# Input rows loaded by group, the opening barrier removed, and keys of raw context projected first in the last layer

**Trace summary.** The page is one execution under the profiler, slowest core; times in us unless marked ns, Lnnn a source line. Parts: engine busy times, 40 slices in busy tenths (PEclk is TensorE's granted clock), DMA queues, the critical chain, the costliest instruction groups (busy, mean ns, idle before and its releaser), DMA issues. The chain is left out here.

```text
span 1498.9 us, 34284 instructions
## 1 busy us (share of the span) xinstructions
PE 1303.9 (87%) x13938; PEld 1060.6 (71%) x13938; DVE 673.5 (45%) x1410; ACT 621.7 (41%) x1444; POOL 399.8 (27%) x517
## 2 busy tenths in 40 slices
PE   3899999974399999997578759999999999868997
PEld 1566666653389999995366647888888888656665
DVE  3576777763321000003265145645545454335666
ACT  1444544420245444552222115555546555425442
POOL 5223335155100000003270024343424333142200
PEclk9999999985699999998777669999999999989999
DMA  9900000011589999994510000000000000000000
GB/s 347 406 3 2 2 2 2 2 40 46 183 287 329 324 325 331 329 325 122 207 30 2 2 1 1 2 2 1 1 2 1 2 2 1 1 1 2 16 16 30
DMA packets 83324, 139.67 MB, mean 93 GB/s; under 512 B 5344, under 2 KB 63712, under 8 KB 83040
## 3 DMA queue, kind: packets, MB, share of 16 engines
q1 hardware_dynamic: 78816, 128.07, 24.3%
q0 software_dynamic: 3072, 8.39, 1.6%
q10 hardware_dynamic: 1280, 1.01, 0.2%
HBM read 108.36 MB, written 29.10 MB: 92 GB/s over the span
## 5 line engine op out<-in xcount | busy, mean ns | idle before, releaser
L1344 ACT ACTIVATE w_ca<-scores,fc1b 128x128 f32<-128x128 f32 x312 | 113.9, 368 | 138.6 <-PE scores L1300 118.6
L873 ACT ACTIVATE reg<-scores 128x1024 f32<-128x1024 f32 x96 | 93.0, 1021 | 153.3 <-PE scores L663 147.0
L1300 PEld LDWEIGHTS scores<-reg 128*128 128x128 f32 x1248 | 147.3, 194 | 4.6 <-issue 2.6
L1300 PE MATMUL scores<-reg 128*128 128x128 f32 x1248 | 147.7, 277 | 2.1 <-issue 1.1
L943 DVE TENSOR_REDUCE reg<-scores 128x8 f32<-128x1024 f32 x96 | 113.0, 1219 | 66.7 <-PE scores L653 62.0
L1310 PE MATMUL bank<-reg,w_ca 128*128 128x256 f32 x624 | 141.1, 379 | 0.3 <-DVE small L1358 0.3
L2042 ACT ACTIVATE reg<-reg,mx 128x128 f32<-128x128 f32 x256 | 99.2, 389 | 83.1 <-DVE mx L2222 82.8
L1310 PEld LDWEIGHTS bank<-reg,w_ca 128*128 128x128 f32 x624 | 115.6, 190 | 14.5 <-DVE small L1358 0.3
L1367 DVE TENSOR_TENSOR reg<-bank,reg 128x256 f32<-128x256 f32 x39 | 16.6, 425 | 240.1 <-PE bank L1310 227.9
L2131 POOL TENSOR_TENSOR reg<-reg,rden 128x512 f32<-128x512 f32 x64 | 66.7, 1042 | 211.4 <-DVE rden L2227 211.3
L1958 PE MATMUL scores<-reg 128*128 128x128 f32 x1024 | 122.4, 279 | 0.5 <-ACT reg L2065 0.5
(11 more groups left out here) (258 smaller groups left out, 2293.9 us busy)
## 6 DMA issues: line engine op xcount, KB each, us to landing
reg<-in_fc SPq DMA_DIRECT2D x78, 1024.0 KB, 7.2
expert_rows<-reg SPq DMA_DIRECT2D x36, 480.0 KB, 14.7
reg<-expert_rows SPq DMA_DIRECT2D x39, 128.0 KB, 5.8
expert_rows<-reg SPq DMA_DIRECT2D x39, 128.0 KB, 6.6
xres<-in_x SPq DMA_DIRECT2D x1, 2048.0 KB, 12.0
ctxr<-in_ctx SPq DMA_DIRECT2D x1, 2048.0 KB, 8.2
w_l<-in_w_l SPq DMA_DIRECT2D x2, 1024.0 KB, 11.8
out<-xres SPq DMA_DIRECT2D x8, 256.0 KB, 3.0
```

What stands on the lines that cost most here:

```text
L873: ins = nc.scalar.activation(PT2[:, t % 2, 2 * half:2 * half + 2, :, :, :].rearrange("p r s c q -> p (r s c q)"), scores4[:, 2 * half:2 * ...
L1300: ins = nc.tensor.matmul(S[n % 4][:, 0:P], up_w8[j % 2][:, c, f * P:(f + 1) * P], xbT[:, j % 2, c, :], start=(c == 0), stop=(c == C - 1))
L1344: nc.scalar.activation(h1[:, j % 2, f, :], S[n % 4][:, 0:P], ACT.Gelu, bias=fc1b[:, bass.ds(e * FC + f, 1)]).then_inc(M["fc1_free"], 1)
```

**Old kernel.**

- time, median of 3 runs: 1503.37 us (1501.27 to 1503.64)
- the profiled execution: 1500.63 us, its span 1498.9 us
- TensorE busy: 1303.9 us, 87% of the span
- VectorE, ScalarE, GpSimd busy: 673.5, 621.7, 399.8 us
- opening barrier, to the first statistics: 13.87 us after the start
- first statistics of the last layer: 1329.18 us

**Task.**

```python
# layer 0 (first part): self-attention, then cross-attention to the normed context, then experts
q = _ln(latents, sa_ln_g, sa_ln_b)
x = latents + _mha(q, q, sa_in_w, sa_in_b, sa_out_w, sa_out_b)
...
# layer 3: queries from normed x, keys and values from the context as it is
xn = layer_norm(x, ln_gamma, ln_beta)
q = xn @ bit_quant(Wq).T + bq
k = context @ bit_quant(Wk).T + bk
v = context @ bit_quant(Wv).T + bv
scores = jnp.einsum('bqhd,bkhd->bhqk', q, k) * SCALE
probs = jax.nn.softmax(scores, axis=-1)
out = jnp.einsum('bhqk,bhkd->bqhd', probs, v).reshape(B, T, C)
return residual + (out @ bit_quant(Wo).T + bo)
```

**Change tried.** The block ahead of the first stage and its barrier are gone. Its loads and constants move into the first block of `attention`: x is loaded in four parts, one for each group, with the first weights behind part 0, and each engine waits for the constants and small tables itself. In both calls the rows of group 0 are centred by VectorE, after the bias constants, in place of GpSimd. The clearing of the padded values is split in two halves. In the last layer, whose keys come from the raw context, group 0 is done by a sequence of its own, `raw_group`: the context is turned first, the keys projected, then x turned, the values, and the queries. The product that gives the value bias (`value_bias`) then comes behind this sequence and no longer ahead of it; VectorE waits for it before it takes the statistics of group 1.

```diff
@@ -204,6 +204,7 @@
 
         ld = {n: sem("ld_" + n) for n in ("x", "ctx", "small", "sa", "ca", "l1", "l3", "l2", "zeros", "mask", "fc2b")}
         stored = sem("stored")
+        ld_x = [sem(f"ld_x{g}") for g in range(B // GB)]
         ld_pick = [sem(f"ld_pick{b}") for b in range(B)]
         up_in = [sem("up_in0"), sem("up_in1")]
         rows_in = [sem("rows_in0"), sem("rows_in1")]
@@ -276,35 +277,36 @@
         assert ZN * ZEROS * P == SROWS * D
         assert ZN <= GB * D
         zeros = view(17408, [ZN])
-        with nc.Block(no_gpsimd_drain=True) as block:
-            @block.sync
-            def _(sp):
-                sp.dma_start(xres[:], A["x"].rearrange("b p d -> p b d")).then_inc(ld["x"], 16)
-                sp.dma_start(w_sa[:], A["w_sa"].rearrange("(c p) n -> p c n", p=P)).then_inc(ld["sa"], 16)
-
-            @block.scalar
-            def _(act):
-                for t, n in ((cols, "cols"), (rows, "rows"), (fc1b, "fc1b"), (rb, "rb"), (sbias, "sbias"),
-                             (rope, "rope"), (shape_c, "shape_c")):
-                    act.dma_start(t[:], A[n]).then_inc(ld["small"], 16)
-                act.dma_start(rw[:], A["rw"].rearrange("(c p) e -> p c e", p=P)).then_inc(ld["small"], 16)
-                act.wait_ge(ld["small"], 16 * 8)
-
-            @block.gpsimd
-            def _(pool):
-                nc.gpsimd.memset(ident[:], 0.0).then_inc(M["const"], 1)
-                nc.gpsimd.memset(ones[:], 1.0)
-                nc.gpsimd.memset(nhalf[:], -0.5)
-                nc.gpsimd.memset(zeros, 0.0)
-                nc.gpsimd.memset(ones_half[:, 0, 0:DH], 0.0)
-                nc.gpsimd.memset(ones_half[:, 0, DH:2 * DH], 1.0)
-                nc.gpsimd.memset(ones_half[:, 1, 0:DH], 1.0)
-                nc.gpsimd.memset(ones_half[:, 1, DH:2 * DH], 0.0)
-                pool.wait_ge(M["const"], 1)
-                nc.gpsimd.affine_select(out=ident[:], in_=ident[:], compare_op=ALU.not_equal, fill=1.0, base=0,
-                                        pattern=[[-1, P]], channel_multiplier=1)
-
-        end_turn()
+        N_CONST = 9
+
+        def first_rows(sp):
+
+            for g in range(G):
+                sp.dma_start(xres[:, g * GB:(g + 1) * GB, :], A["x"].rearrange("b p d -> p b d")[:, g * GB:(g + 1) * GB, :])\
+                    .then_inc(ld_x[g], 16)
+                if g == 0:
+                    sp.dma_start(w_sa[:], A["w_sa"].rearrange("(c p) n -> p c n", p=P)).then_inc(ld["sa"], 16)
+
+        def small_loads(act):
+
+            for t, n in ((cols, "cols"), (shape_c, "shape_c"), (rows, "rows"), (fc1b, "fc1b"), (rb, "rb"), (sbias, "sbias"),
+                         (rope, "rope")):
+                act.dma_start(t[:], A[n]).then_inc(ld["small"], 16)
+            act.dma_start(rw[:], A["rw"].rearrange("(c p) e -> p c e", p=P)).then_inc(ld["small"], 16)
+
+        def make_constants(pool):
+
+            nc.gpsimd.memset(ident[:], 0.0).then_inc(M["const"], 1)
+            nc.gpsimd.memset(ones[:], 1.0).then_inc(M["const"], 1)
+            nc.gpsimd.memset(nhalf[:], -0.5).then_inc(M["const"], 1)
+            pool.wait_ge(M["const"], 3)
+            nc.gpsimd.affine_select(out=ident[:], in_=ident[:], compare_op=ALU.not_equal, fill=1.0, base=0,
+                                    pattern=[[-1, P]], channel_multiplier=1).then_inc(M["const"], 1)
+            nc.gpsimd.memset(ones_half[:, 0, 0:DH], 0.0).then_inc(M["const"], 1)
+            nc.gpsimd.memset(ones_half[:, 0, DH:2 * DH], 1.0).then_inc(M["const"], 1)
+            nc.gpsimd.memset(ones_half[:, 1, 0:DH], 1.0).then_inc(M["const"], 1)
+            nc.gpsimd.memset(ones_half[:, 1, DH:2 * DH], 0.0).then_inc(M["const"], 1)
+            nc.gpsimd.memset(zeros, 0.0).then_inc(M["const"], 1)
 
         def load_the_rest(sp):
 
@@ -312,6 +314,7 @@
             for n, t in (("ca", w_ca), ("l1", w_l1), ("l3", w_l3)):
                 sp.dma_start(t[:], A["w_" + n].rearrange("(c p) n -> p c n", p=P)).then_inc(ld[n], 16)
 
+            sp.wait_ge(M["const"], N_CONST)
             for k in range(ZEROS):
                 sp.dma_start(xs_dram.rearrange("(p r) d -> p (r d)", p=P)[:, k * ZN:(k + 1) * ZN], zeros)\
                     .then_inc(ld["zeros"], 16)
@@ -549,6 +552,12 @@
             in_a, in_b, in_c = [], [], []
             for t in range(-5, END):
                 g, phase = group_at(t)
+                if g == 0 and stage_of(0)["kv"] == "raw":
+                    if phase == 0:
+                        in_a += [("hc0", 0), ("k0", 0), ("k1", 0), ("hx0", 0)]
+                        in_b += [("hc1", 0), ("hx1", 0), ("v0", 0), ("q1", 0)]
+                        in_c += [("v1", 0), ("q0", 0)]
+                    continue
                 if g < NG and phase == 0:
                     in_a.append(("hx0", g))
                     in_b.append(("hx1", g))
@@ -616,6 +625,9 @@
             def rows_of(r):
                 return slice(32 * r, 32 * r + 32)
 
+            raw_first = stage_of(0)["kv"] == "raw"
+            first_program = not cross(0)
+
             with nc.Block(no_gpsimd_drain=True) as block:
                 @block.tensor
                 def _(pe):
@@ -710,10 +722,32 @@
                                                    start=(c == 0), stop=(c == C - 1))
                         ins.then_inc(done, 1)
 
-                    value_bias(0, banks[4], M["row_full"])
+                    def raw_group():
+                        turn_ctx("hc0", 0)
+                        turn_ctx("hc1", 0)
+                        await_moved(pe, ("hc0", 0))
+                        await_moved(pe, ("hc1", 0))
+                        project("k0", 0, D, cT_a)
+                        project("k1", 0, D + P, cT_a)
+                        turn("hx0", 0, x_rows, M["hx_ok"], GB)
+                        turn("hx1", 0, x_rows, M["hx_ok"], GB)
+                        values("v0", 0)
+                        values("v1", 0)
+                        await_moved(pe, ("hx0", 0))
+                        await_moved(pe, ("hx1", 0))
+                        project("q0", 0, 0, hT_a)
+                        project("q1", 0, P, hT_a)
+
+                    if first_program:
+                        pe.wait_ge(M["const"], N_CONST)
+                    if not raw_first:
+                        value_bias(0, banks[4], M["row_full"])
 
                     for t in range(-5, END):
-                        g, phase = group_at(t)
+                        if raw_first and t == -5:
+                            raw_group()
+                            value_bias(0, banks[4], M["row_full"])
+                        g, phase = group_at(t) if t >= -1 or not raw_first else (NG, 0)
                         if 0 <= t + 1 < N:
                             if (t + 1) % GB == 0:
                                 for n in ("q0", "q1", "k0", "k1"):
@@ -835,9 +869,27 @@
                         nc.scalar.activation(pairs, bank[:, :].rearrange("p (n s d) -> p n s d", s=2, d=DH), ACT.Copy)\
                             .then_inc(free((name, g)), 1)
 
+                    if first_program:
+                        small_loads(act)
+                        act.wait_ge(ld["small"], 16 * 8)
                     act.wait_ge(M["bias_ok"], 2 * len(stages))
+                    def raw_group():
+                        normed("hc0", 0)
+                        normed("hc1", 0)
+                        keys("k0", 0)
+                        keys("k1", 0)
+                        normed("hx0", 0)
+                        normed("hx1", 0)
+                        act.wait_ge(M["pad_ok"], 1)
+                        padded_values("v0", 0)
+                        padded_values("v1", 0)
+                        queries("q0", 0)
+                        queries("q1", 0)
+
                     for t in range(-5, END):
-                        g, phase = group_at(t - 1)
+                        if raw_first and t == -5:
+                            raw_group()
+                        g, phase = group_at(t - 1) if t >= 0 or not raw_first else (NG, 0)
                         if t > -5 and g < NG:
                             if phase == 0:
                                 normed("hx1", g)
@@ -846,14 +898,14 @@
                             if phase == 2 and cross(g):
                                 queries("q1", g)
                             if phase == 3:
-                                if g == 0:
-                                    act.wait_ge(M["pad_ok"], 1)
+                                if g < 2:
+                                    act.wait_ge(M["pad_ok"], g + 1)
                                 padded_values("v0", g)
                             if phase == 1:
                                 queries("q0", g)
                             if phase == 3:
                                 padded_values("v1", g)
-                        g, phase = group_at(t)
+                        g, phase = group_at(t) if t >= -1 or not raw_first else (NG, 0)
```

(22 more changed lines are left out.)

**After the run.** Change in run time: +0.7%.

| | before | with the change |
|---|---|---|
| time, median of 10 runs | 1502.32 us (1500.04 to 1503.64) | 1513.55 us (1506.43 to 1519.64) |
| ratio | | 1.007, 95% interval 1.0049 to 1.009 |
| span of the profiled execution | 1498.9 us | 1505.3 us |
| first maxima of layer 0 | 42.66 us | 35.86 us |
| first statistics of the last layer | 1329.18 us | 1321.91 us |

The first maxima are VectorE's first reduction of the scores, those of batch 0; from then on the layer is in its steady stage. The change makes the kernel slower: the medians lie 11.2 us apart, and the excess of the ratio over 1, times 1502.3, is 10.5 us, with 7.4 to 13.5 as its interval. The profiled execution itself (1507.18 us) lies at the low end of these runs, so its span is 6.4 us over the one before and not 10.5.

The account below looks back on a forecast made before the run. The prediction took TensorE to bound the steady stages, so that only the readiness of each attention call's first group counts. It summed 1503.4 - 5.4 (opening) + 9.5 (last layer) = 1507.5 us, range 1500 to 1512.

Parts of the forecast that it names:

- a later last layer: Start of the last layer: first maxima move from 1353.77 to about 1363 us, a loss of 9 to 10.
- the lower clock of TensorE: Last layer's new sequence: would end later than about 1351 us if TensorE's clock is low; no size given.
- The opening: Start of layer 0: constants at 13 us, turning of x at about 17.2 instead of 22.56, a gain of 5.4.
- The serial sequence: Last layer's start: chain through few banks, from bias constants at about 1332.4 to its end at about 1351 us.
- Two keys with their moves: In the last layer's new sequence: two key projections sharing a bank, with their moves, counted at 6.8 us.
- the values with their last move: In the last layer's new sequence, after x is turned and moved: the values, counted at 4 us.
- The hold behind the value bias: Last layer, after the sequence: value bias and group 1's statistics, sums and centring, estimated 10 us, delay VectorE's first maxima.
- The sum: Whole kernel: 1503.4 us less 5.4 for the opening plus 9.5 for the last layer, giving 1507.5 us.

**Why the prediction was wrong.**

The prediction was 1507.5 us with a range of 1500 to 1512: slower, by a sooner opening less a later last layer. The direction was right, and so were the waits that it named; the measured 1513.55 us lies above the range. The step that failed is the length of the new sequence at the start of the last layer (context turned, keys, x turned, values, queries). It was counted at 18.6 us from the bias constants to its end and took 24.7. Its products were priced at the rate of a dense stretch, and the lower clock of TensorE, named in passing, had no term in the sum.

**Main cause of the loss.** The kernel went from 1502.32 to 1513.55 us because the new order of the last layer costs about 19 us, more than the rest of the change gains: with the old order put back, and all else as changed, the kernel took 1494.91 us, ratio 0.9943 against 1.007 with the change. The larger part is the value bias. This small product moved behind the whole first group on TensorE, and VectorE takes the statistics of group 1 only after it. GpSimd then adds the bias rows, forms the deviations and centres group 1 (4.86 us). VectorE's next statistics, those of group 2, wait for this centring, and only behind them come the maxima of batch 0. The scores of batch 0 were started at 1351.65 us and read at 1361.73. With the value bias alone put ahead of the sequence the kernel took 1501.12 us, ratio 0.9983, and the last layer came from its first statistics to its first maxima in 28.9 us in place of 39.8; with the old order it took 20.9. So 10.9 of these 18.9 us hang on the place of one product, and 8.0 on the sequence.

**The opening: right in kind, a little too small.** The prediction said that the small tables, and not the barrier, hold the first constants, at about 13 us, and that turning of x starts at 17.2. It was 12.88 and 16.39, so turning gained 6.2 us against 5.4 forecast, and the first maxima of layer 0 came 6.8 us earlier. The four-part load of x helps only as far as the statistics: they are done by 7.3 us and VectorE then waits 5.61 us for a table of 8 KB.

**The serial sequence: the step that failed.** The prediction saw that the two key projections share a bank, so that each waits for ScalarE to move the one before it out, and counted 18.6 us from the bias constants to the end of the sequence (its terms add up to 18.8). It took 24.7 (1325.2 to 1349.9). The difference lies in the rates. It took a projection at 1.9 us from the kernel before, where four ran without a gap. In the sequence TensorE waits between its jobs (3.4 us before the first projection, 1.5 after each), the mean granted clock from the first statistics to the end of the sequence was 0.70 (1.00 is 2.4 GHz, 0.50 is 1.2 GHz), it was 0.50 while the first key projection ran, and the two key projections took 3.75 and 3.50 us, the values 6.71 where they took 3.62 before. Two keys with their moves came to 10.3 us against 6.8 forecast, the values with their last move to 7.4 against 4. These two terms are the miss. With TensorE kept busy, as told next, the way from the first statistics to the end of the sequence took 21.7 us, and the forecast for it was 1351 - 1329.2 = 21.8: what the forecast lacked is the clock.

The trace of the kernel before had both rates. In its last layer, while TensorE came out of its waits, 8 turns took 1.97 us and the mean granted clock of 1328 to 1343 us was 0.66; behind the projections and the scores 8 such turns took 1.10:

```profile
1337.83 1.97 PE L629 MATMUL bank<-ident,reg 128*128 128x128 f32 x8 [4.08 <-POOL reg L898]
...
1353.63 1.10 PE L629 MATMUL bank<-ident,reg 128*128 128x128 f32 x8
```
```profile
1328.00:1343.00 15.00, 6.91 (x23) 4.88 (x24) 9.21 (x25) 2.75 (x4) 11.02 (x13) 0.66 0.00 0
```

The clock is a consequence and not a coincidence: with 40 idle turns of the identity put into the waits the granted clock of the stretch was 1.00, the projections took 1.95 and 1.98 us, the values 3.72, and the stretch 21.7 us in place of 28.0. The Trainium skill, "TensorE: Matmul & The Clock Gate", section "What's actually happening", has the rule: "the default state is throttled, and activity releases the throttle". The traces agree, 0.70 with the waits against 1.00 with them filled.

**The hold behind the value bias: right.** Forecast were 12 us from the end of the sequence to the first maxima; it was 1361.73 - 1349.90 = 11.8. The order of one queue is what makes it cost: the maxima need nothing from group 1, but stand behind statistics that do. The Trainium skill, "TensorE: Matmul & The Clock Gate", section "Architectural detail: the array is 16× 32×32, not 1× 128×128", says that ScalarE and VectorE take their instructions strictly in order. The trace agrees: VectorE was idle for 7.11 us until GpSimd's centring, with the scores of batch 0 complete in their banks for all of it.

**The sum.** With the terms as the traces show them, -6.8 for the opening and 39.8 - 24.6 = +15.2 for the last layer, it is +8.4 us; the forecast had -5.4 and +9.5. The forecast would then have been 1503.4 + 8.4 = 1511.8 us, 1.7 below the measured median and still in the stated range. The traces do not give the whole loss either: behind the first maxima the last layer took 143.6 us against 145.1, and the two profiled executions lie 6.4 us apart where the medians lie 11.2. In the runs of the change the time went roughly with the mean granted clock of TensorE, from 1506.43 us at 0.922 to 1519.64 at 0.909; in 19 runs of the kernel before that clock was 0.918 to 0.924. In which stretch the longer runs lose it, no trace shows: this part of the cause stays open.

**One trace is not enough for the total.** Four kernels with the new opening have the same program up to the last layer: the change, the one with the old order put back, the one with the value bias first, and the one with added turns in the last layer. Their last layers began at 1321.91, 1321.70, 1330.26 and 1325.28 us; before, it was 1329.18. So this position differs by 8.6 us with nothing changed ahead of it, and says little of an opening's gain. Nearly all of that difference, 8.4 us, is already there at the first product of line 1378 of the kernel with the change (399.1 to 407.5 us). The stretches from first statistics to first maxima repeat far better (39.8 and 40.0 us in two kernels with the same last layer), so the terms are read there and the total from the medians.

**What to carry to other kernels.**

When independent work is moved to the front of a stage, look at what moves behind it. Here that was a small product (1 to 2 us of TensorE) that another engine's queue hung on, and putting it first again brought the first maxima 10.9 us forward. Price a serial start, in which TensorE waits for each move, from rows in which it waited too, and not from a dense stretch: here 3.75 us against 1.9 for a projection. A barrier's removal gains only up to the next thing that all wait for; here that was the last of the small tables, and the first constants began 3.1 us sooner and no more.

**What the runs showed of the hardware that was not expected.**

Adding 40 matrix turns to a stretch of 28.0 us shortened it to 21.7, because the granted clock of TensorE rose from 0.70 to 1.00. After 3.4 us without work the first key projection took 3.75 us; with the value bias and the turning of the context directly ahead of it, and 0.73 us of idling between, it took 1.96. That did not last through the sequence: the values took 5.39 us there, against 6.71 with the change and 3.72 with the waits filled.

A table of 8 KB, issued on ScalarE's queue at 4.63 us, landed 8.2 us later. In the kernel before, issued at 4.24 us, it took 8.3, though SyncE's queue then held x whole and the weights, and with the change x in four parts, the weights ahead of three of them, and from 5.95 us the context too.
